# Value sums of attention multiplied by the reciprocals on VectorE, with a reordered end of attention

### What does this kernel compute?

```python
q, k, v = jnp.moveaxis((h @ Wqkv + bqkv).reshape(B, L, 3, H, HD), 2, 0)
attn = jnp.einsum('blhd,bmhd->bhlm', q, k) * HD ** (-0.5)
attn = jax.nn.softmax(attn, axis=-1)
out = jnp.einsum('bhlm,bmhd->blhd', attn, v).reshape(B, L, D)
x = x + gate_msa * (out @ Wproj + bproj)
```

### Which lines change?

VectorE makes the multiplication itself, right after the reciprocals, in all four windows (`divided(b)` is true for every batch), waiting first for its own two results; GpSimd leaves it out everywhere. The end of attention gets another order: the first half's transposes stand ahead of the last pair of `pv` products and go to the four free buffers of `s_max`, the second half's transposes stand behind the second projection, and VectorE and ScalarE follow that order.

```diff
+    def divided(b):
+
+        return b >= 0
...
@@ (TensorE, behind the windows)
-            for r in range(8 - LAG, 8):
-                use_pair(NB - 1, H - 1, r)
-
-            for u in range(NT):
+            def tail_rows(u, places):
+
                 pe.wait_ge(o_ready, NB * 2 * H - 1 + u)
                 for fc in range(KC):
-                    if u or fc >= 2:
-                        pe.wait_ge(r_lo, R_END + KC * u + fc - 1)
-                    transpose_chunk(s_exp[fc % 2][:], lambda g: o_rows[:, TG * u + g, :], fc).then_inc(tp_full, 1)
...
+                    if fc >= len(places):
+                        pe.wait_ge(r_lo, R_END + KC * u + fc - len(places) + 1)
+                    transpose_chunk(places[fc % len(places)], lambda g: o_rows[:, TG * u + g, :], fc).then_inc(tp_full, 1)
+
+            def tail_projection(n):
+                if n >= TG:
+                    pe.wait_ge(wk_free, n - TG + 1)
+                pe.wait_ge(r_lo, R_END + KC * (n // TG + 1))
+                projection(work(n % TG), n, range(KC)).then_inc(wk_full, 1)
+
+            for r in range(8 - LAG, 7):
+                use_pair(NB - 1, H - 1, r)
+            tail_rows(0, [work(g) for g in range(TG)])
+            use_pair(NB - 1, H - 1, 7)
+            pe.wait_ge(gate_in, NB * 32)
+            for n in range(2):
+                tail_projection(n)
+            tail_rows(1, [s_exp[g][:] for g in range(2)])
+            for n in range(2, GPB):
+                tail_projection(n)
...
@@ (ScalarE, behind the windows)
-                    high(r_hi, [(s_exp[fc % 2][:], h_hi[u][:, fc, :])])
+                    high(r_hi, [(s_exp[fc % 2][:] if u else work(fc), h_hi[u][:, fc, :])])
...
@@ (GpSimd, window and behind)
-                        if r == 4 and (h or b):
+                        if r == 4 and (h or b) and not divided(b if h else b - 1):
                             normalise(b if h else b - 1, (h - 1) % H, 1)
-                        if r == 7:
+                        if r == 7 and not divided(b):
                             normalise(b, h, 0)
...
-            normalise(NB - 1, H - 1, 1)
...
@@ (VectorE, take_pv)
-                if n >= 2:
+                if divided(b):
+                    dve.wait_ge(o_ready, n)
+                elif n >= 2:
                     dve.wait_ge(o_ready, n - 1)
                 nc.vector.tensor_reduce(o_sum[half][:], pv[:, :, 0:2 * HD].rearrange("p g (s d) -> p g d s", s=2),
                                         AX_X, ALU.add).then_inc(sum_done, 1)
                 nc.vector.reciprocal(inv_l[half][:], pv[:, :, VW - 1]).then_inc(inv_done, 1)
+                if divided(b):
+                    if h % KC == 0 and b:
+                        dve.wait_ge(bg_full, bg_at[b, ("o", half, h // KC)] + 1)
+                    dve.wait_ge(sum_done, n + 2)
+                    dve.wait_ge(inv_done, n + 2)
+                    nc.vector.tensor_tensor(o_rows[:, TG * half:TG * (half + 1), h * HD:(h + 1) * HD], o_sum[half][:],
+                                            inv_l[half][:].unsqueeze(2).to_broadcast([P, TG, HD]),
+                                            ALU.mult).then_inc(o_ready, 1)
...
@@ (VectorE, behind the windows)
             low_part(NB - 1, H - 1, 7)
-            take_pv(NB - 1, H - 1, 1)
...
+            tail_low(0)
+            take_pv(NB - 1, H - 1, 1)
+            for n in range(2):
+                tail_gated(n)
+            tail_low(1)
+            for n in range(2, GPB):
+                tail_gated(n)
```

More of the change, by code:

```diff
@@ L1095, in _, with tail_low, tail_gated @@
                 window(b)
-            low_part(NB - 1, H - 1, 7)
-            take_pv(NB - 1, H - 1, 1)
-            for u in range(NT):
+            def tail_low(u):
                 for fc in range(KC):
                     dve.wait_ge(r_hi, R_END + KC * u + fc + 1)
[L1102 to L1105, removed]
+                    norm_low(s_exp[fc % 2][:] if u else work(fc), r_lo, u, fc)
+            def tail_gated(n):
+                gated_product(NB, n, work(n % TG), wk_full, NT * 3 * KC + n + 1, wk_free)
+            low_part(NB - 1, H - 1, 7)
+            tail_low(0)
[5 more added lines that the diff above has]
+                tail_gated(n)
 def feed_forward(nc, ctx, t, dram):
```

### Where does the old version spend its time?

The page is one execution under the profiler, slowest core; times in us unless marked ns, Lnnn a source line. Parts: engine busy times, 40 slices in busy tenths (PEclk is TensorE's granted clock), DMA queues, the critical chain, the costliest instruction groups (busy, mean ns, idle before and its releaser), DMA issues.

```text
span 2721.7 us, 47279 instructions
## 1 busy us (share of the span) xinstructions
PE 2572.5 (95%) x19228; PEld 1303.9 (48%) x19228; DVE 1697.8 (62%) x2466; ACT 993.5 (37%) x1722; POOL 1193.5 (44%) x791
## 2 busy tenths in 40 slices
PE   8788999999999998987699999999999999999997
PEld 3334565555555554444244444444444444444443
DVE  4378778887788778784573655436554365533654
ACT  4236556565556556554331121112211122111221
POOL 1057778987899779997201210002100021000310
PEclk9799999999999999998799999999999999999999
DMA  3131002210221102111431001000010000100001
GB/s 142 55 128 58 20 24 83 71 25 21 73 72 33 25 19 58 48 44 38 179 124 62 9 8 70 1 1 9 9 71 1 1 9 8 71 1 1 9 8 70
DMA packets 47479, 119.45 MB, mean 44 GB/s; under 512 B 10031, under 2 KB 10183, under 8 KB 41854
## 3 DMA queue, kind: packets, MB, share of 16 engines
q1 hardware_dynamic: 46238, 116.26, 13.2%
q10 hardware_dynamic: 1024, 0.13, 0.0%
HBM read 72.04 MB, written 18.96 MB: 33 GB/s over the span
## 4 chain that ended last, share of the span: by engine, by line
PE 50%; DVE 1%; DMA 0%; issue 0%; POOL 0%; DVEq 0%; POOLq 0%
PE hid L1288 24%; PE acc L1303 24%; PE tp L1268 2%; DMA fx<-x_dram 0%; DVE fh_lo L1423 0%; DVE fh_hi L1421 0%; DVE fgated L1476 0%; DVE fstats L1444 0%; DVE wf_lo L1432 0%; DVE xn L1459 0%; POOL frstd L1389 0%; DVE fx L1479 0%; DVE fmv L1449 0%; DVE fvar_eps L1451 0%; DVEq L1477 0%
## 5 line engine op out<-in xcount | busy, mean ns | idle before, releaser
L861 POOL TENSOR_TENSOR p_lo<-p 128x1024 f16<-128x1024 f32 x448 | 877.8, 1979 | 264.7 <-ACT p L767 264.4
L1005 DVE TENSOR_REDUCE neg_max<-s_max 128x1 bf16<-128x1024 f32 x512 | 616.6, 1219 | 168.6 <-PE s_max L552 161.0
L767 ACT ACTIVATE p<-s_exp 128x512 f32<-128x512 f32 x1024 | 562.6, 596 | 399.7 <-PE s_exp L569 389.8
L1338 ACT ACTIVATE fr<-hid,cols 128x512 f32<-128x512 f32 x256 | 176.1, 688 | 967.3 <-PE hid L1288 963.5
L1389 POOL TENSOR_TENSOR frstd<-fvar_eps,minus_half 128x4 f32<-128x4 f32 x25 | 25.6, 1023 | 1073.4 <-DVE fvar_eps L1451 1073.4
L1421 DVE CAST a_hi<-fr 128x512 f16<-128x512 f32 x256 | 123.2, 481 | 566.9 <-ACT fr L1338 564.3
L1288 PE MATMUL hid<-fh_hi,wf_hi 128*128 128x512 f16 x1024 | 389.1, 380 | 6.6 <-DVE fh_lo L1423 6.6
L1288 PE MATMUL hid<-fh_lo,wf_hi 128*128 128x512 bf16 x1024 | 389.1, 380 | 0.0
L1288 PE MATMUL hid<-fh_hi,wf_lo 128*128 128x512 f16 x1024 | 388.9, 380 | 0.0
L1303 PE MATMUL acc<-wf_hi,a_hi 128*128 128x512 f16 x1024 | 388.1, 379 | 0.0
L1303 PE MATMUL acc<-wf_lo,a_hi 128*128 128x512 bf16 x1024 | 388.1, 379 | 0.0
(11 more groups left out here) (192 smaller groups left out, 3018.6 us busy)
## 6 DMA issues: line engine op xcount, KB each, us to landing
fx<-x_dram SPq DMA_DIRECT2D x10, 1024.0 KB, 4.8
fgates<-in_w SPq DMA_DIRECT2D x10, 1024.0 KB, 4.8
xt<-in_x SPq DMA_DIRECT2D x8, 1024.0 KB, 9.2
q_st<-qk_hi SPq DMA_DIRECT2D x128, 64.0 KB, 2.0
k_st<-qk_hi SPq DMA_DIRECT2D x128, 64.0 KB, 2.0
xr<-in_x SPq DMA_DIRECT2D x32, 256.0 KB, 3.4
x_dram<-xr SPq DMA_DIRECT2D x32, 256.0 KB, 2.4
out<-fx SPq DMA_DIRECT2D x8, 1024.0 KB, 5.2
```

What stands on the lines that cost most here:

```text
L767: nc.scalar.activation(p32[:, r % RING, i % 2, :], s_exp[i % 2][:], ACT.Exp, scale=SCALE).then_inc(exp_done, 1)
L861: nc.gpsimd.tensor_tensor(p_lo[r % RING][:].rearrange("p c n -> p (c n)"), flat, flat.bitcast(BF16)[:, 1::2], ALU.subtract).then_inc(lo_po ...
L1005: nc.vector.tensor_reduce(neg_max[:, e, i:i + 1], s_max[(SM_USES * h + i) % 2][:], AX_XY, ALU.max, negate=True).then_inc(sm_free, 1)
L1338: nc.scalar.activation(r32[n % 4][:], src, func, bias=bias, scale=scale).then_inc(r32_full, 1)
```

### How fast was the old version?

| | |
|---|---|
| median of 3 executions | 2724.24 us (2723.3 to 2734.74) |
| profiled execution, its time / its span | 2723.52 us / 2721.7 us |
| PE, DVE, ACT, POOL busy over the span | 95%, 62%, 37%, 44% |
| attention windows | from about 150 us to 1272 us |
| serial end of attention | about 1272 us to 1310 us |
| 430 to 710 us (280 us), busy | PE 268.19, DVE 226.40, ACT 170.02, POOL 242.53 |
| `neg_max` on DVE (L1005), x512 | 616.6 us busy, 1219 ns each; idle before it 168.6, of which PE `s_max` 161.0 |
| `pv` matmul (L590), idle of PE before it | 48.4 us, of which DVE `inv_l` 23.7 |
| `o_sum` (L1020) and `inv_l` (L1022) on DVE, x128 each | median 414 ns and 171 ns |
| 155 to 1272 us, PE waited for POOL `p_lo` / for DVE `inv_l` | 16.1 us / 23.7 us |
| 985 to 1272 us, PE waited for the same two | 16.1 us / 13.2 us |
| 155 to 1272 us, POOL waited for ACT `p` | 156.9 us, of which 985 to 1272 us: 13.0 |

### Faster or slower?

New time over old: 1.0085, so slower.

The changed kernel takes 2749.84 us (median of 6, 2745.26 to 2758.95), the kernel before on the same chip 2726.45 us: a ratio of 1.0085, 95% interval 1.0071 to 1.010. It is 23 us slower; I had forecast 2712 us, a gain.

The account below looks back on a forecast made before the run. TensorE was taken to bound the first three windows, GpSimd about twelve heads of the last; -12 (last window) + 6 (first three) - 5 (serial end) = -11 us, a little more by clock: 2712 us, 2703 to 2724 in eight of ten cases.

Parts of the forecast that it names:

- The price of one multiplication: On VectorE, 128 multiplications at 250 ns plus 100 ns wait on its own results: 0.35 us each, 45 us in all.
- The first three windows: TensorE sets the pace, so GpSimd's relief gives nothing; a sixth of VectorE's 34 us reaches TensorE: 6 us lost.
- The last window: GpSimd, busy 213.0 of 214 us, sets the pace of about twelve heads; 24 multiplications (15.4 us) leave it: 12 us gained.
- The serial end: TensorE's 4.4 us of waits between transposes and projections shrink to about 1.5 us; early transposes hide about 2 us: 5 us gained.
- The way to the other side: VectorE passes over half of each multiplication to TensorE: about 2725 us, up to 2740 us; slower by over 0.5%: 0.08.
- The clock that would rise: TensorE's clock, 0.93 of full from 1200 to 1272 us, may rise when it waits less: a little more gain.

### Why was the prediction wrong?

The main cause of the slowdown: VectorE's multiplication of two tensors in SBUF doesn't run beside GpSimd's low parts, but waits until the running one is over. It took 775 ns on average instead of the 0.29 us that it takes when GpSimd is idle or about to end, and it stands in VectorE's order right ahead of the maxima that TensorE's next scores wait for: TensorE stood 29.4 us before these scores, against 17.6 us before the change. Three runs show it. With an instruction of the same size, place and waits, but with one SBUF input, each took 285 to 290 ns and the kernel 0.9986 of the time before, against 1.0085 with the multiplication: 27 us for the wait. With that one-input instruction stretched to 0.69 and 0.95 us, so that it held VectorE about as long as the multiplication had but waited for no one, the kernel was back at 1.0062. And with the multiplications left out altogether it was at 0.9963. The Trainium skill, SBUF — State Buffer, section "Who interferes with whom", says that a VectorE instruction with two SBUF inputs contends with a GpSimd instruction that reads SBUF, that this contention is an exclusive lock, that the order of issue decides which of the two blocks, and that VectorE's reductions never contend on this chip. The trace agrees: 126 of 128 multiplications began while GpSimd was busy, and 105 of those ended 146 to 149 ns behind the GpSimd instruction; 128 reductions in their place took 285 to 290 ns.

Two steps of the prediction failed. It forecast 2712 of 2724.24 us, a ratio of 0.9955, and 1.0085 was measured. Of the 0.0130 between them 0.0099 is the wait inside the multiplication. What is left, 0.0031 or 8 us, fits the gain in the last window that didn't come: with the wait gone that window was 3.7 us shorter than before, not 12.

Point by point:

- **The price of one multiplication, 0.25 us and 0.1 us for the wait on its own results.** The second part held: 14.0 us over 128, 0.11 us. The first is the main step that failed: it measured 0.775 us. I scaled from the reciprocal (171 ns) and the sum (414 ns), which both read PSUM, and so had no row of an instruction that reads two tensors in SBUF. The kernel before had such rows. VectorE's own low part, of always the same size, took anything from 1202 to 2977 ns:

```profile
L1011 DVE TENSOR_TENSOR p_lo<-p x64: 1202/1568/2977, 162.1 to 1266.3; 128x1024 f16<-128x1024 f32 x64
```

  and GpSimd's multiplication had a median of 401 ns and a maximum of 1384:

```profile
L840 POOL TENSOR_TENSOR o_rows<-o_sum,inv_l x128: 390/401/1384, 157.3 to 1273.4; 128x128 f32<-128x128 f32 x128
```

  On GpSimd the multiplication came in between low parts of the same engine, mostly where VectorE held nothing. On VectorE it met a running low part nearly always.

- **The first three windows: nothing gained from GpSimd, 6 us lost through VectorE.** The direction was right, the size was not. They took 2.4, 8.5 and 5.1 us more, 16.0 us together; when VectorE multiplied only in the last window, they were back to within 0.3 us of before. I had let a sixth of 96 times 0.35 us reach TensorE; the multiplications there lasted 689 to 746 ns on average by window, not 250. Beside the kernel with the 0.29 us instruction the three windows lost 13.2 us.

- **The last window: 12 us gained, because GpSimd was busy 213 of 214 us.** This is the second step that failed, wrong in sign. The window took 13.1 us more, and 17.5 us more when the multiplication was moved in that window alone. Two errors add up. First, by the traces GpSimd's full busy time didn't make it the pacemaker: with no multiplication on either engine the window was 1.6 us shorter than with only the end reordered (243.5 against 245.1 us), although 21.1 us of work had left GpSimd, and with the 0.29 us instruction on VectorE it was 240.8 us. Over all four windows neither gained: 1135.0 and 1133.9 us, against 1133.8 with only the end reordered. GpSimd's time went into longer low parts (2012 against 1951 ns) and into waiting for exponentials (15.5 against 5.1 us). TensorE had waited for GpSimd's low parts only 11.7 us in that window, and 8.8 of these stayed; the 12 us of the prediction took away the whole of that wait. Second, a GpSimd that is nearly always inside a low part is the worst neighbour for the moved instruction: it took 943 ns there on average, more than in any other window.

- **The serial end: 5 us gained.** Right in size, and partly for the reason given. From the last exponential to the last residual it was 44.3 us before and 39.6 us in the changed kernel, and 40.2 us with the reordered end alone. That kernel took 0.999 (0.9972 to 1.0007) of the time before, so the gain shows in the trace and not in the times. TensorE's waits between transposes and projections fell from 4.4 to 2.2 us in the changed kernel, where one of 1.5 us was to stay. Its busy time in the stretch fell as well, from 34.1 to 31.9 us with the same 200 matmuls, at a granted clock of 0.91 instead of 0.88.

- **The way to the other side.** I named VectorE passing its multiplications on to TensorE, with 2725 us, or 2740 us if all were passed on. The path was the right one, but not for the price assumed: at 0.29 us each nothing clear of zero was passed on. The upper value was too low, since it was worked out from 0.35 us each. All of 128 times 0.775 and 0.11 us is 113 us, of which the windows lost 29.1 us. VectorE's idle time before the maxima took most of the rest: 155.1 us before and 91.2 after.

- **The clock that would rise.** From the last exponential to the last residual it was 0.88 before and 0.91 after, but in the last window it went from 0.98 to 0.97: nothing gained from it there. Beside the kernel with the 0.29 us instruction it is part of the loss. TensorE, with the same work, was busy 216.9 us in the last window at a granted clock of 0.97, against 210.7 us at 0.99; over the four windows that is 13.4 of the 30.0 us by which they differ.

Not shown: that a real multiplication with a single SBUF input would bring what the one-input stand-in did, since the stand-in left the division out, and no form of the multiplication other than the two-input one was tried. Whether GpSimd's relief is worth anything with nothing to pay for it is also open: by the medians it is 3.1 us, by the ratios 0.9963 (0.9941 to 0.9985) against 0.999 (0.9972 to 1.0007), by the four windows nothing. And the single traces that are compared are not all of runs at their median: with only the end reordered the profiled run was 4.9 us below it.

### What carries over to other kernels?

Before work moves between VectorE and GpSimd, look at where its inputs lie and at the spread of durations of like instructions: the same shape at 1202 and at 2977 ns was a wait for the other engine here, and the moved instruction paid what was left of the neighbour's one. An engine that is busy 98% of a window isn't therefore what the window waits for. What TensorE waited for it (here 11.7 us of 244.5) was nearer to what its relief gave (1.6 and 4.3 us in two traces) than the 21.1 us of work that left, and still above it, as 8.8 us of the wait stayed. And an instruction is priced by a row with the same kind of operands, not only by one of the same size.

### What I had not expected of the hardware

- The wait leaves a sharp mark. A blocked multiplication ended 146 to 149 ns behind the GpSimd instruction, a blocked low part of VectorE (1024 elements, 1215 ns alone) 1079 to 1082 ns behind it in most cases: each about 0.14 us less than its length alone, as if the first 0.14 us of the reported length passed before the block. The figure of the low part is the same in the kernel before.
- Which engine waits is a matter of who comes first. In the kernel before, at 1160.61 us VectorE began a low part of 1.41 us; GpSimd's multiplication, begun at 1160.90, took 1.38 us instead of 0.40 and ended 0.26 us behind it. All 11 of GpSimd's multiplications that took over 1 us there began inside a low part of VectorE.
- One of the 128 multiplications took 2062 ns: an addition of GpSimd had 63 ns to go, but a low part followed at once, 22 ns behind the multiplication's start, and VectorE sat through that one as well. So one wait can be longer than what is left of the neighbour's instruction. It doesn't have to be: another multiplication met an addition with 67 ns to go and a low part 24 ns behind its start, and took 292 ns. What tells the two apart is not shown.
